# First attention: who issues the transposing moves, who turns which row, and who inverts the row sums

## The edit

PE now turns the first head's row in every fourth step only (instead of every second), and DVE turns the others, so that 36 rows go by PE (64 before) and 220 by DVE (192 before). In the last group PE turns all four rows, and no moves are issued for it. Of the 16 moves of a group, ACT issues 4 (those from the last 32 partitions) and SP 12; a group with no row of PE's moves four rows in each DMA, the others three. The row sums are inverted by POOL, as a power of minus one, right ahead of its multiplication. Ahead of the attention, the one-hot table lies in 128 partitions instead of 32, ACT copies the bias row instead of DVE, the first weights are loaded before the bias row is stored, the first tables inside the norm's block, and ACT's table of exponentials is loaded before its first copies.

```diff
+    CHUNKS = 4
+    def __init__(self, nc, S, held, a):
+        self.S, self.a = S, a
...
-        self.emb = held.enter_context(nc.sbuf_tensor("emb", [BUCKETS, L0_HEADS], FP32))
-        self.onehot = held.enter_context(nc.sbuf_tensor("onehot", [BUCKETS, 2 * SEQ], FP32))
+        self.emb = held.enter_context(nc.sbuf_tensor("emb", [self.CHUNKS * BUCKETS, L0_HEADS], FP32))
+        self.onehot = held.enter_context(nc.sbuf_tensor("onehot", [self.CHUNKS * BUCKETS, BANK], FP32))
...
-            sp.dma_start(self.S.X[:, b * TPB:(b + 1) * TPB, :],
-                         self.x[b, :, :].rearrange("(i p) d -> p i d", p=P)).then_inc(self.got_x[b], 16)
-        sp.dma_start(self.onehot[:, :], self.bucket_onehot).then_inc(self.got_emb, 16)
-        sp.dma_start(self.emb[:, :], self.rel_emb).then_inc(self.got_emb, 16)
-        sp.wait_ge(self.vec_copied, 4)
-        sp.dma_start(self.S.bias_vec, self.bias_row[:, :]).then_inc(self.vec_stored, 16)
+            sp.dma_start(S.X[:, b * TPB:(b + 1) * TPB, :],
+                         a["L0_attn_x"][b, :, :].rearrange("(i p) d -> p i d", p=P)).then_inc(self.got_x[b], 16)
+        sp.dma_start(self.onehot[:, :], a["bucket_onehot"]).then_inc(self.got_emb, 16)
+        for c in range(self.CHUNKS):
+            sp.dma_start(self.emb[c * BUCKETS:(c + 1) * BUCKETS, :], a["L0_attn_rel_emb"]).then_inc(self.got_emb, 16)
+        S.load_weights(sp, 0)
+        sp.wait_ge(self.vec_copied, self.CHUNKS)
+        sp.dma_start(S.bias_vec, self.bias_row[:, :]).then_inc(self.vec_stored, 16)
         sp.wait_ge(self.vec_stored, 16)
-
+        S.load_tables(sp, 0)
...
-        pe.wait_ge(self.got_emb, 32)
-        for c in range(4):
-            pe.matmul(self.bias_ps[:, c, :], self.emb[:, :], self.onehot[:, c * BANK:(c + 1) * BANK],
+        pe.wait_ge(self.got_emb, 16 + 16 * self.CHUNKS)
+        for c in range(self.CHUNKS):
+            rows = slice(c * BUCKETS, (c + 1) * BUCKETS)
+            pe.matmul(self.bias_ps[:, c, :], self.emb[rows, :], self.onehot[rows, :],
                       start=True, stop=True).then_inc(self.vec_ready, 1)
...
-    def vector(self, dve):
-        for c in range(4):
-            dve.wait_ge(self.vec_ready, c + 1)
-            dve.tensor_copy(self.bias_row[:, c * BANK:(c + 1) * BANK], self.bias_ps[:, c, :]).then_inc(self.vec_copied, 1)
+    def after_root(self, act, g):
+        if g < 2:
+            for c in range(2 * g, 2 * g + 2):
+                act.wait_ge(self.vec_ready, c + 1)
+                act.activation(self.bias_row[:, c * BANK:(c + 1) * BANK], self.bias_ps[:, c, :],
+                               ACT.Copy).then_inc(self.vec_copied, 1)
...
-    FLAT_ROWS = 3
+    TURN_EVERY = 4
+    FIRST_FLAT = 0
+    ACT_QUADS = (3,)
...
+    MOVED = GROUPS - 1
+    def by_pe(m, h):
+        return m >= PER_GROUP * MOVED or (m % TURN_EVERY == 0 and h == 0)
+    def place(m, h):
+        return 2 * h + m % PER_GROUP
+    ROWS = [(m, h) for m in range(STEPS) for h in range(2)]
+    PE_ROW = {row: n for n, row in enumerate(row for row in ROWS if by_pe(*row))}
+    FLAT_ROW = {row: n for n, row in enumerate(row for row in ROWS if not by_pe(*row))}
...
+        def move(queue, G, quads):
+            flat_rows = [row for row in FLAT_ROW if row[0] // PER_GROUP == G]
+            queue.wait_ge(flat_turned, max(FLAT_ROW[row] for row in flat_rows) + 1)
+            if G >= GROUP_RING:
+                queue.wait_ge(pv_done, G - GROUP_RING + 1)
+            lo, hi = min(place(*row) for row in flat_rows), max(place(*row) for row in flat_rows) + 1
+            for src in quads:
+                for dst in range(QUADS):
+                    queue.dma_start(probsT[dst * BLOCK:(dst + 1) * BLOCK, G % GROUP_RING, src, lo:hi, :],
+                                    flat[src * BLOCK:(src + 1) * BLOCK, G % FLAT_RING, dst, lo - FIRST_FLAT:hi - FIRST_FLAT, :]
+                                    ).then_inc(moved[G % 2], 16)
         @block.sync
         def _(sp):
-            def move(G):
-                sp.wait_ge(flat_turned, FLAT_ROWS * (G + 1))
-                if G >= GROUP_RING:
-                    sp.wait_ge(pv_done, G - GROUP_RING + 1)
-                for src in range(QUADS):
-                    for dst in range(QUADS):
-                        sp.dma_start(probsT[dst * BLOCK:(dst + 1) * BLOCK, G % GROUP_RING, src, 1:4, :],
-                                     flat[src * BLOCK:(src + 1) * BLOCK, G % FLAT_RING, dst, :, :]).then_inc(moved[G % 2], 16)
-            load(sp, 0)
             sp.dma_start(bo_rows[:, :], bo.partition_broadcast(P)).then_inc(bo_in, 16)
             sp.dma_start(wo[:, :, :], Wo.rearrange("(a p) n -> p a n", p=P)).then_inc(S.wo_in, 16)
-            load(sp, 1)
+            S.load_weights(sp, 1)
+            S.load_tables(sp, 1)
             sp.dma_start(S.gateT[:, :], gate_w.rearrange("e d -> d e"),
                          allow_slow_non_contiguous=True).then_inc(S.gate_in, 16)
-            for G in range(GROUPS):
-                move(G)
+            for G in range(MOVED):
+                move(sp, G, [src for src in range(QUADS) if src not in ACT_QUADS])
...
-            def turn_probs(m):
-                pe.wait_ge(probs_scaled, 2 * m + 1)
-                if m >= PER_GROUP:
-                    pe.wait_ge(turned_copied, m // PER_GROUP)
+            def turn_probs(m, h):
+                pe.wait_ge(probs_scaled, 2 * m + h + 1)
+                if PE_ROW[m, h] > 0:
+                    pe.wait_ge(turned_copied, PE_ROW[m, h])
                 for kb in range(KB):
-                    last = pe.transpose(turned[:, kb * P:(kb + 1) * P], probs[:, m % RING, 0, kb * P:(kb + 1) * P],
+                    last = pe.transpose(turned[:, kb * P:(kb + 1) * P], probs[:, m % RING, h, kb * P:(kb + 1) * P],
                                         S.ident[:, :])
                 last.then_inc(probs_turned, 1)
             def pv(G, part):
                 u = G * PER_GROUP // TILE_STEPS
                 b, slot = u % BATCH, G % GROUP_RING
                 if part == 0:
-                    pe.wait_ge(turned_copied, G + 1)
-                    pe.wait_ge(moved[G % 2], 256 * (G // 2 + 1))
+                    last_step = PER_GROUP * G + PER_GROUP - 1
+                    pe.wait_ge(turned_copied, max(PE_ROW[row] for row in PE_ROW if row[0] <= last_step) + 1)
+                    if G < MOVED:
+                        pe.wait_ge(moved[G % 2], 256 * (G // 2 + 1))
...
-                    turn_probs(m)
+                if by_pe(m, 0):
+                    turn_probs(m, 0)
...
+                if by_pe(m, 1):
+                    turn_probs(m, 1)
...
-            def invert_sum(m, h):
-                dve.wait_ge(exp_done, 2 * m + h + 1)
-                dve.reciprocal(inv[:, m % RING, h:h + 1], sums[:, m % RING, h:h + 1]).then_inc(sums_inverted, 1)
             def turn_flat(m, h):
                 G, s = divmod(m, PER_GROUP)
                 dve.wait_ge(probs_scaled, 2 * m + h + 1)
-                if s == 0 and G >= FLAT_RING:
+                if s == 0 and ((m, 0) not in FLAT_ROW or h == 0) and G >= FLAT_RING:
                     dve.wait_ge(moved[G % 2], 256 * (G // 2))
-                dve.transpose(flat[:, G % FLAT_RING, :, 2 * h + s - 1, :].rearrange("p q (k j) -> p q k j", j=BLOCK),
+                dve.transpose(flat[:, G % FLAT_RING, :, place(m, h) - FIRST_FLAT, :].rearrange("p q (k j) -> p q k j", j=BLOCK),
...
             turn_flat(0, 1)
             for m in range(STEPS):
                 u, t = divmod(m, TILE_STEPS)
                 if m + LOOK < STEPS:
                     bias_max(m + LOOK, 0)
                     bias_max(m + LOOK, 1)
-                    invert_sum(m + LOOK, 0)
-                if (m + 1) % PER_GROUP == 1:
+                if (m + 1, 0) in FLAT_ROW:
                     turn_flat(m + 1, 0)
-                if m + LOOK < STEPS:
-                    invert_sum(m + LOOK, 1)
-                if m + 1 < STEPS:
+                if (m + 1, 1) in FLAT_ROW:
...
+            pool.memset(minus_one[:, :], -1.0).then_inc(pool_made, 1)
+            pool.wait_ge(pool_made, 1)
             pool.wait_ge(bo_in, 16)
             pool.tensor_tensor(S.X[:, :, :], S.X[:, :, :], bo_rows[:, None, :].broadcast_to([P, TILES, DIM]),
-                               ALU.add).then_inc(bo_added, 1)
+                               ALU.add).then_inc(pool_made, 1)
             for m in range(STEPS):
                 for h in range(2):
+                    pool.wait_ge(exp_done, 2 * m + h + 1)
+                    pool.tensor_tensor(inv[:, m % RING, h:h + 1], sums[:, m % RING, h:h + 1], minus_one[:, :],
+                                       ALU.pow).then_inc(sums_inverted, 1)
                     pool.wait_ge(sums_inverted, 2 * m + h + 1)
                     pool.tensor_tensor(probs[:, m % RING, h, :], probs[:, m % RING, h, :],
                                        inv[:, m % RING, h:h + 1].broadcast_to([P, SEQ]), ALU.mult).then_inc(probs_scaled, 1)
...
```

(85 more changed lines are left out.)

## What the kernel has to compute

```python
x = L0_attn_x
x = x + _L0_attn_ref(_layernorm(x, axis=-1), ...)   # 16 heads of 64, 2 x 1024 tokens of 128
...
def _L0_attn_ref(x, Wq, Wkv, Wo, bo, rel_emb):
    ...
    dots = jnp.einsum('bhid,bhjd->bhij', q, k) * scale
    dots = dots + _rel_bias(rel_emb, n)[None]
    attn = jax.nn.softmax(dots, axis=-1)
    out = jnp.einsum('bhij,bhjd->bhid', attn, v)
    out = out.transpose(0, 2, 1, 3).reshape(b, n, h * d)
    return out @ Wo + bo
...
x = x + _L0_ffn_ref(_layernorm(x, axis=-1), ...)    # 8 experts
x = x + _L1_attn_ref(_layernorm(x, axis=-1), ...)
x = x + _L1_ffn_ref(_layernorm(x, axis=-1), ...)
```

## Baseline

| what | value |
|---|---|
| median of 3 runs | 1325.66 us (1324.43 to 1326.78) |
| the profiled execution: its time, its span | 1325.75 us, 1323.9 us |
| attention, first projection to last sum into X | 23.0 us to 743.9 us |
| DVE's last transpose into flat ends | 717.5 us |
| busy in 200 to 400 us: PE, DVE, ACT, POOL | 199.12, 168.91, 124.19, 141.80 us of 200 |
| granted TensorE clock in 200 to 400 us | 1.00 |
| mean share of the 16 DMA engines in 200 to 400 us | 0.68 |
| DVE idle ahead of its inversions, 200 to 600 us | 49.6 us |
| POOL idle waiting for the inverse, 200 to 600 us | 120.3 us |

### Its profile

One profiled execution on the slowest core, in us unless ns is written; L12 is line 12 of the kernel. 1 busy time (PEld: TensorE's weight loads), 2 busy tenths in 40 slices (PEclk: granted clock), 3 DMA queues, 4 the chain that ended last, 5 costly groups with the idle time before them and its releaser, 6 DMA issues. The chain is left out here.

```text
span 1323.9 us, 20879 instructions
## 1 busy us (share of the span) xinstructions
PE 1171.0 (88%) x7014; PEld 704.6 (53%) x7014; DVE 964.3 (73%) x2117; ACT 650.6 (49%) x1294; POOL 600.9 (45%) x349
## 2 busy tenths in 40 slices
PE   6799999999999999999997599999589998786475
PEld 2345555555555555555454456666456666665344
DVE  3788788888888788887885354444557778856996
ACT  2666566666666566656653122222257777222221
POOL 1776676777677676766774000000033453201243
PEclk9999999999999999999998689999679999896697
DMA  5466676766767667676656100000100000100000
GB/s 152 119 145 151 175 183 159 185 171 174 184 158 185 165 173 185 158 182 177 151 145 152 48 13 12 25 12 13 33 19 2 1 3 1 50 33 0 0 8 24
DMA packets 80698, 129.93 MB, mean 98 GB/s; under 512 B 23350, under 2 KB 46486, under 8 KB 80550
## 3 DMA queue, kind: packets, MB, share of 16 engines
q1 hardware_dynamic: 69366, 115.69, 34.1%
q10 hardware_dynamic: 11232, 12.98, 4.0%
HBM read 26.70 MB, written 1.23 MB: 21 GB/s over the span
## 5 line engine op out<-in xcount | busy, mean ns | idle before, releaser
L443 POOL TENSOR_TENSOR probs<-probs,row_inv 128x1024 f32<-128x1024 f32 x256 | 479.5, 1894 | 201.1 <-DVE row_inv L397 201.1
L451 ACT ACTIVATE probs<-probs,neg_max 128x1024 f32<-128x1024 f32 x256 | 293.6, 1148 | 258.6 <-DVE neg_max L393 258.6
L393 DVE CUSTOM_DVE_ANT_0 probs<-scores,bias_table 128x1024 f32<-128x1024 f32 x256 | 300.9, 1210 | 27.3 <-PE scores L283 26.3
L283 PE MATMUL scores<-kT,qT 64*128 64x512 f32 x1024 | 256.1, 619 | 15.7 <-DVE neg_max L393 15.4
L349 PE MATMUL out_ps<-probsT,v 128*64 128x256 f32 x2048 | 252.4, 389 | 15.3 <-issue 8.2
L403 DVE STREAM_TRANSPOSE flat<-probs 128x1024 f32<-128x1024 f32 x192 | 234.0, 1230 | 18.9 <-DMA probsT<-flat 12.2
L349 PEld LDWEIGHTS out_ps<-probsT,v 128*64 128x64 f32 x2048 | 139.3, 138 | 165.0 <-issue 84.1
L283 PEld LDWEIGHTS scores<-kT,qT 64*128 64x128 f32 x1024 | 88.7, 187 | 133.6 <-issue 71.0
L561 PE MATMUL hidden_ps<-XT,w 128*128 128x512 f32 x256 | 118.4, 606 | 0.5 <-DVE hidden L631 0.5
L756 POOL TENSOR_TENSOR l_probs_n<-l_probs,l_inv 128x1024 f32<-128x1024 f32 x32 | 60.6, 1894 | 104.5 <-DVE l_inv L882 104.5
L593 ACT ACTIVATE silu<-hidden_ps 128x512 f32<-128x512 f32 x64 | 38.2, 597 | 128.9 <-PE hidden_ps L561 128.9
(11 more groups left out here) (269 smaller groups left out, 1497.7 us busy)
## 6 DMA issues: line engine op xcount, KB each, us to landing
probsT<-flat SPq DMA_DIRECT2D x1024, 96.0 KB, 2.2
bias_table<-bias_vec ACTq DMA_DIRECT2D x60, 192.0 KB, 3.5
bias_table<-bias_vec SPq DMA_DIRECT2D x4, 960.0 KB, 8.1
w<-in_L_ffn_w SPq DMA_DIRECT2D x16, 128.0 KB, 2.1
X<-in_L_attn_x SPq DMA_DIRECT2D x2, 512.0 KB, 5.5
w2s<-in_L_ffn_w SPq DMA_DIRECT2D x8, 128.0 KB, 2.2
slotT<-rank_dram SPq DMA_DIRECT2D x2, 512.0 KB
out<-X SPq DMA_DIRECT2D x4, 256.0 KB, 2.3
```

What stands on the lines that cost most here:

```text
L283: last = pe.matmul(scores[:, h, half * BANK:(half + 1) * BANK], qT[h * DH:(h + 1) * DH, b, t * P:(t + 1) * P], kT[h * DH:(h + 1) * DH, b, ...
L393: dve.tensor_tensor_reduce(probs[:, m % RING, h, :], scores[:, h, :], table[:, parity, h, t * P:t * P + SEQ], -1.0, 3e38, ALU.add, ALU.min ...
L443: pool.tensor_tensor(probs[:, m % RING, h, :], probs[:, m % RING, h, :], inv[:, m % RING, h:h + 1].broadcast_to([P, SEQ]), ALU.mult).then_ ...
L451: act.activation(probs[:, m % RING, h, :], probs[:, m % RING, h, :], ACT.Exp, bias=neg_max[:, m % RING, h:h + 1], scale=-1.0, accum_out=su ...
```

## On the chip

Run time went down by 3.2%.

The kernel after takes 1283.36 us (median of 4 runs, 1281.93 to 1285.33), the kernel before 1325.30 us beside it; the ratio is 0.968 with a 95% interval of 0.9657 to 0.9703. The profiled execution of the kernel after has a span of 1281.8 us, 42.1 us less than that of the kernel before.

A forecast was written before the change was run, and what follows sets the result against it. The prediction took SyncE's issuing to bound the steady attention, PE close behind. Steps 23, end 15 and start 5 us sum to 43 us off 1325.7, giving 1283 us, range 1266 to 1308 us.

The forecast's parts named there:

- The steps' term: Steady attention: PE and DVE, sharing one score buffer, step at about 5.2 instead of 5.38 us, 23 us over 128 steps.
- PE's saving of 0.24 us a step: Steady attention: PE loses 28 turns of 1.09 us, about 31 us in all or 0.24 a step.
- DVE's 5.1 us: Steady attention: with 28 more transposes (34 us) and 256 fewer inversions (39 us), DVE comes near 5.1 us a step.
- The end's term: Attention's end: no move is waited for and PE turns the last group, an estimated 15 of 26.4 us.
- The start's term: Kernel's start: weights no longer wait for the stored bias row, and projection and tables come earlier, 5 us.
- The rival that lost: Steady attention: power and handoffs near 0.9 us each, POOL stepping at 5.6 us, 28 us more; 1334 us, slower 0.06.
- The other half of the rival: Steady attention: after the gains at both ends, issues ACT must make between exponentials cost as much again; 1334 us.

## Looking back

### Why the prediction was right, and where its terms were off

**The time.** 1283 us were predicted and 1283.4 us measured, with faster as the way. The terms of the sum were less good than the sum: 23 us for the steps, 15 for the end, 5 for the start were forecast, and 28.7, 8.0 and 4.8 us were measured (first bias row at 32.9 and then 28.1 us, steps from first to last bias row 676.9 and then 648.2 us, from there to the last sum into X 33.4 and then 25.4 us). Two errors of 6 and 7 us cancelled.

**The main cause.** The 42 us came from lifting two limits of the step that stood side by side: SyncE's issuing of 16 moves for two steps, and PE's sequence together with DVE's. (A step is 128 queries against all keys, for two heads; there are 128.) Six kernels show it, with the step read from first to last bias row:

| who issues the moves | PE turns a row in every | who inverts the sums | a step, us | kernel, us |
|---|---|---|---|---|
| SyncE 16 (the kernel before) | second step | DVE | 5.31 | 1325.3 |
| SyncE 12, ACT 4 | second step | DVE | 5.31 | 1316.7 |
| SyncE 16 | fourth step | POOL | 5.34 | 1315.4 |
| SyncE 12, ACT 4 | second step | POOL | 5.23 | 1303.3 |
| SyncE 12, ACT 4 | fourth step | DVE | 5.19 | 1300.3 |
| SyncE 12, ACT 4 (the kernel after) | fourth step | POOL | 5.08 | 1283.4 |

The first two kernels have the old start and the old last group, the other four the new ones. Lifting the issuing alone leaves the step at 5.31 us, and so does everything but the issuing (5.34 us). Once ACT issues its quarter, PE's fewer turned rows and the inversions on POOL each bring something alone, 0.12 and 0.08 us of a step, and both together 0.23 us. So it is the issuing and the rest that hide each other. Undone one at a time and against the kernel after, issuing costs 32.0 us, PE's turned rows 20.0 us and the inversions 16.9 us; the sum of 68.9 us is more than the 41.9 us that the whole change brought.

**What bound the kernel before.** The prediction said that SyncE's issuing bounds the steady steps, with PE close behind. PE was closer than that: with the issuing lifted alone the steps gained nothing. DVE's order was also a part of the second limit, which the prediction did not say: with issuing shared and PE's rows unchanged, taking the inversions off DVE brought the step from 5.31 to 5.23 us. The prediction reckoned 5.38 us a step from 51 issues in 34.31 us; the steps took 5.31 us. They ran a little ahead of the moves (0.669 us from one issue to the next, 5.35 us a step), and this was paid at the end: SyncE's last issue ended 22 us after the last bias row began (732.3 and 709.8 us).

**The steps' term (23 us forecast, 28.7 us measured).** The reasoning was that PE and DVE near 5.1 us each, tied by one score buffer, would step at 5.2 instead of 5.38 us. Both steps were too high, the first by 0.07 us and the second by 0.12 us. PE's saving of 0.24 us a step was right: its busy time fell from 5.27 to 5.03 us a step. DVE's 5.1 us was given without a sum and was not: it was busy 4.47 us a step, and the waits ahead of its reciprocals (49.6 us of 400 us) were gone. With one of the two that far from its limit the shared buffer cost less than was priced; DVE waited 35.4 us of 400 us for scores. That this is why is argued, as no run changed the buffer.

**The end's term (15 us forecast, 8.0 us measured).** This term was mis-sized most. The lag was there: in the kernel before PE waited twice for the last moves, 5.27 and 4.84 us, and ran its next 32 products after each at a granted clock of 0.65 and 0.68 on average, in 5.55 and 5.36 us, where 64 products took 7.13 us in the kernel after. By these times the lag cost near 14 us, an estimate: 10.1 us of waits and 3.8 us of slow products. What the forecast left out is what stands in its place. PE's turning of the last rows one after the other is a chain too, and from the last bias row to the last sum into X the kernel still takes 25.4 us (33.4 before). Nor was it needed that PE turn the last group: with only a quarter of the issues moved to ACT this stretch took 25.9 us, and with SyncE issuing all moves but PE turning the last group 25.8 us. Either was enough.

**The start's term (5 us forecast, 4.8 us measured).** Weights that no longer wait for the stored bias row did what was expected: PE's idle time ahead of the first projection fell from 3.86 to 0.94 us. The other 2.0 us were not foreseen: the layer norm's work on PE ended at 17.12 us and not at 19.11 us, with the four products that make the bias row down from 7.00 to 1.90 us ahead of it. No run separates the two.

**The rival that lost.** A power dear enough to make POOL the limit (0.9 us with its handoffs was named) would have cost the gain. It took 0.547 us; with its handoffs POOL needs 4.95 us a step, just under the 5.08 us of the step. With a 0.189 us operation in its place the profiled steps were 5.7 us shorter in all and the median 1.8 us lower, within the noise. The margin was small: 0.07 us more for each power would have made POOL the limit. That last is worked out (5.08 - 4.95, over two powers) and was not run. The other half of the rival was ACT's issues. They took 0.62 us each and cost ACT 44.5 us of idle time in 400 us, most of it out of the time it had waited for DVE (150.6 and then 111.1 us). The rival's time of 1334 us holds no term for them: 1325.7 us, 28 us more for POOL's slower step and 20 us less at the two ends are 1333.7 us already, and with the issues costing as much again it would have been higher.

### What to carry to other kernels

Count the DMAs an engine issues in a step, not only their bytes: 16 issues at 0.67 us for two steps were one of the two limits of this kernel while the DMA engines were at 0.69. Before lifting a limit, work out what the next engine needs for the same step; where the two lie within 1%, as here (5.35 us of issuing against a step of 5.31 us without it), either alone yields almost nothing, and a trial of one part alone (8.3 us of 42) says little about its worth in the whole. An engine's busy time and waits always add up to the window, so they do not show that it is a limit; a run that takes work off it does. When a wait at the end is to go, price what will stand in its place as well (here 14 us of lag brought 8.0 us). Work that is dearer on another engine (0.547 against 0.153 us) can still be right to move there, if that engine has the time and the one freed also loses its waits for the operand.

### What was not expected of the hardware

The four bias products with 32 rows of contraction (8 matmul instructions on 512 columns) took 7.00 us while all read the same 32 partitions, one behind the other, and 1.90 us once each product read its own 32 partitions. One instruction still took 1.04 us, but they ran side by side, 3.7 times as fast together, at a granted clock of 1.00 in both kernels. The Trainium skill ("TensorE: Matmul & The Clock Gate", section "Why this matters for your kernels") says that small products placed on distinct groups of 32 partitions run at once, with 3.07 times measured for four of 512 columns; the trace agrees and shows somewhat more.

An issue of SyncE took the same with moves of 96 KB alone and with half of them at 128 KB (median 0.592 us, 0.669 and 0.675 us from one to the next), and one of ACT 0.62 us. POOL's power on 128x1 took 0.547 us and a multiplication of the same operands 0.189 us.

PE had stood idle for 5.27 and 4.84 us at the attention's end, and in the products behind each of these waits the granted clock read 0.50, the lower of its two levels (1.2 and 2.4 GHz), before it was 1.00 again. So each wait cost PE nearly 2 us more than its own length: 32 products took 5.55 and 5.36 us there, and half of the 64 that ran at 1.00 in the kernel after took 3.57 us.
